# Layer 3's cross attention: one orientation of the likeness computed and the other turned on TensorE, scores two groups ahead, the division on ScalarE

### What does this kernel compute?

```python
def _L3_xattn_ref(X, C, sim_alpha, sim_beta):
    K = C.shape[1]
    sim = jax.nn.sigmoid(sim_beta + sim_alpha * jnp.einsum('bkd,btd->bkt', C, X))
    max_idx = jnp.argmax(sim, axis=1)
    mask = jax.nn.one_hot(max_idx, K, axis=1, dtype=sim.dtype)
    sim_out = sim * mask
    agg = jnp.einsum('bkt,btd->bkd', sim_out, X) + C
    denom = jnp.sum(mask, axis=-1, keepdims=True) + 1.0
    out_k = agg / denom
    out = jnp.einsum('bkt,bkd->btd', sim, out_k)
    return X + out
...
x = x + _L3_xattn_ref(_layernorm(x, axis=-1), ctx_1024, L3_xattn_sim_alpha, L3_xattn_sim_beta)
x = x + _L3_ffn_ref(_layernorm(x, axis=-1), ...)
```

### What was edited?

Only the orientation with tokens on the partitions is computed from the operands. After the sigmoid TensorE turns it into the other one with eight 64x64 matmuls against the identity (`flip`), into bank 3, and ScalarE copies it to a new tile. So exponential, addition and reciprocal work on 128x256 instead of 128x512. The likeness and the exponential run two groups ahead of the aggregation instead of one; the token turns of a group move behind the output matmuls of the group two before. ScalarE multiplies the aggregated rows by the inverse counts, in four operations of 128x128 with a scale for each partition, instead of VectorE in one of 128x512.

```diff
--- before.py
+++ after.py
@@ -2183,27 +2183,30 @@
     nc = k.nc
     layer_norm(k, k.x, k.h, "l3x_ln", add_to=k.x)
     with Stage(nc) as st:
...
         hg = st.sb("l3x_h_group", [D, 2, GW])
         tm = st.sb("l3x_token_major", [128, 2, 2, TPG, D])
-        sim = st.sb("l3x_sim", [128, 2, 2, TPG, S])
+        sim = st.sb("l3x_sim", [128, 2, TPG, S])
+        simf = st.sb("l3x_sim_flipped", [128, 2, TPG, S])
         pick = st.sb("l3x_pick", [128, 3, TPG, S])
         small = st.sb("l3x_small", [128, 3, TPG])
         okk = st.sb("l3x_rows", [128, TPG, D])
         ones = st.sb("l3x_ones", [128, 1])
         neg = st.sb("l3x_negated", [128, 2])
-        both = lambda par: sim[:, par].rearrange("p a t s -> p (a t s)")
+        flat = lambda a, par: a[:, par].rearrange("p t s -> p (t s)")
+        quads = [(t, slice(b * 64, b * 64 + 64), b) for t in range(TPG) for b in range(2)]
 
         def turns(eng, step):
+
 
             with eng.Fori(0, G // 2 - 1) as it:
                 for par in range(2):
-                    step(it * 2 + par, par, False)
-            for par in range(2):
-                step(G - 2 + par, par, par == 1)
+                    step(it * 2 + par, par, True, True)
+            step(G - 2, 0, True, False)
+            step(G - 1, 1, False, False)
 
         with st.block() as block:
             @block.gpsimd
@@ -2216,74 +2219,104 @@
 
             @block.tensor
             def _(pe):
+                ident = k.w("c_ident")
+
                 def likeness(g):
-
                     pe.wait_ge(staged, count(g + 1))
                     pe.wait_ge(e_ready, count(g))
-                    for a in range(2):
-                        for t in range(TPG):
-                            for b in range(2):
-                                c = slice(t * 128 + b * 64, t * 128 + b * 64 + 64)
-                                m = nc.tensor.matmul(k.bank(2)[b * 64:b * 64 + 64, a * 256 + t * S:a * 256 + t * S + S],
-                                                     hg[:, a, c], hg[:, 1 - a, c])
+                    for t, rows, b in quads:
+                        c = slice(t * 128 + b * 64, t * 128 + b * 64 + 64)
+                        m = nc.tensor.matmul(k.bank(2)[rows, t * S:t * S + S], hg[:, 0, c], hg[:, 1, c])
                     m.then_inc(s_mm, 1)
+
+                def turn(a, t):
+                    return nc.tensor.transpose(k.bank(a)[:, t * D:t * D + D], hg[:, a, t * 128:t * 128 + 128], ident)
+
+                def turn_most(g):
                     pe.wait_ge(turned, count(g))
                     for a in range(2):
                         for t in range(TPG - a):
                             turn(a, t)
 
-                def turn(a, t):
-                    return nc.tensor.transpose(k.bank(a)[:, t * D:t * D + D], hg[:, a, t * 128:t * 128 + 128],
-                                               k.w("c_ident"))
-
-                def last_turn():
+                def turn_last():
                     turn(1, TPG - 1).then_inc(turn_mm, 1)
+
+                def flip(g, par):
+                    for t, rows, b in quads:
+                        m = nc.tensor.matmul(k.bank(3)[rows, t * S:t * S + S], sim[rows, par, t], ident[rows, rows])
+                    m.then_inc(flip_mm, 1)
 
                 pe.wait_ge(ones_set, count(1))
                 likeness(0)
-                last_turn()
-
-                def step(g, par, last):
-                    if not last:
-                        likeness(g + 1)
-
-
+                turn_most(0)
+                turn_last()
+                likeness(1)
+                pe.wait_ge(sim_ready, count(1))
+                flip(0, 0)
+                turn_most(1)
+
+                def step(g, par, next, later):
                     pe.wait_ge(turned, count(g + 1))
                     pe.wait_ge(x_done, count(g))
                     pe.wait_ge(chosen, count(g + 1))
-                    if not last:
-                        last_turn()
-                    for t in range(TPG):
-                        for b in range(2):
-                            rows = slice(b * 64, b * 64 + 64)
-                            nc.tensor.matmul(k.bank(4 + b)[rows, t * D:t * D + D], pick[rows, 2, t], tm[rows, par, 0, t])
-                            m = nc.tensor.matmul(k.bank(6 + b)[rows, t:t + 1], pick[rows, 1, t], ones[rows, :])
+                    if next:
+                        turn_last()
+                    for t, rows, b in quads:
+                        nc.tensor.matmul(k.bank(4 + b)[rows, t * D:t * D + D], pick[rows, 2, t], tm[rows, par, 0, t])
+                        m = nc.tensor.matmul(k.bank(6 + b)[rows, t:t + 1], pick[rows, 1, t], ones[rows, :])
                     m.then_inc(agg_mm, 1)
+                    if next:
+                        pe.wait_ge(sim_ready, count(g + 2))
+                        pe.wait_ge(flipped, count(g + 1))
+                    if later:
+                        likeness(g + 2)
+                    if next:
+                        flip(g + 1, 1 - par)
                     pe.wait_ge(ok_ready, count(g + 1))
-                    for t in range(TPG):
-                        for b in range(2):
-                            rows = slice(b * 64, b * 64 + 64)
-                            m = nc.tensor.matmul(k.bank(6 + b)[:, t * S:t * S + S], okk[rows, t], sim[rows, par, 1, t])
+                    for t, rows, b in quads:
+                        m = nc.tensor.matmul(k.bank(6 + b)[:, t * S:t * S + S], okk[rows, t], simf[rows, par, t])
                     m.then_inc(out_mm, 1)
+                    if later:
+                        turn_most(g + 2)
 
                 turns(pe, step)
 
             @block.scalar
             def _(act):
-                def exp_and_copy(g, par):
+                def exponential(g, par):
                     act.wait_ge(s_mm, count(g + 1))
-                    nc.scalar.activation(both(par), k.bank(2), ACT.Exp, scale=neg[:, 0:1], bias=neg[:, 1:2]).then_inc(e_ready, 1)
+                    nc.scalar.activation(flat(sim, par), k.bank(2, TPG * S), ACT.Exp, scale=neg[:, 0:1], bias=neg[:, 1:2]).then_inc(e_ready, 1)
+
+                def take_turned(g, par):
                     act.wait_ge(turn_mm, count(g + 1))
                     nc.scalar.copy(tm[:, par].rearrange("p a t d -> p (a t d)"), k.ps[:, 0:1024]).then_inc(turned, 1)
 
+                def take_flipped(g, par):
+                    act.wait_ge(flip_mm, count(g + 1))
+                    nc.scalar.copy(flat(simf, par), k.bank(3, TPG * S)).then_inc(flipped, 1)
+
                 nc.scalar.preload_act_table(ACT.Exp)
                 act.wait_ge(ab, count(1))
-                exp_and_copy(0, 0)
-
-                def step(g, par, last):
-                    if not last:
+                exponential(0, 0)
+                take_turned(0, 0)
+                exponential(1, 1)
+                take_flipped(0, 0)
+                take_turned(1, 1)
+
+                def step(g, par, next, later):
+                    if later:
                         act.wait_ge(chosen, count(g + 1))
-                        exp_and_copy(g + 1, 1 - par)
+                        act.wait_ge(flip_mm, count(g + 1))
+                        exponential(g + 2, par)
+                    if next:
+                        act.wait_ge(out_mm, count(g))
+                        take_flipped(g + 1, 1 - par)
+                    act.wait_ge(inverted, count(g + 1))
+                    for t in range(TPG):
+                        m = nc.scalar.activation(okk[:, t], okk[:, t], ACT.Copy, scale=small[:, 2, t:t + 1])
+                    m.then_inc(ok_ready, 1)
+                    if later:
+                        take_turned(g + 2, par)
 
                 turns(act, step)
 
@@ -2296,43 +2329,38 @@
 
                 def sigmoid(g, par):
                     dve.wait_ge(e_ready, count(g + 1))
-                    nc.vector.tensor_scalar(both(par), both(par), 1.0, None, ALU.add).then_inc(plus_one, 1)
+                    nc.vector.tensor_scalar(flat(sim, par), flat(sim, par), 1.0, None, ALU.add).then_inc(plus_one, 1)
                     dve.wait_ge(plus_one, count(g + 1))
-                    nc.vector.reciprocal(both(par), both(par)).then_inc(sim_ready, 1)
+                    nc.vector.reciprocal(flat(sim, par), flat(sim, par)).then_inc(sim_ready, 1)
 
...
                 sigmoid(0, 0)
                 choose(0, 0)
 
-                def step(g, par, last):
-                    if not last:
+                def step(g, par, next, later):
+                    if next:
                         sigmoid(g + 1, 1 - par)
-
                     dve.wait_ge(agg_mm, count(g + 1))
                     dve.wait_ge(turned, count(g + 1))
                     for b in range(2):
                         rows = slice(b * 64, b * 64 + 64)
-                        nc.vector.tensor_tensor(okk[rows].rearrange("p t d -> p (t d)"), k.bank(4 + b)[rows],
```

(29 more changed lines are left out.)

### What did one profiled run look like?

How to read it: one execution, slowest core, us unless ns; L and a number is a source line. 1 busy time by engine, 2 the same in 40 slices (tenths; PEclk the granted TensorE clock), 3 DMA queues, 4 the chain that set the end, 5 groups by cost and what they waited for, 6 DMA issues and landing times. The chain is left out here.

```text
span 2587.3 us, 45247 instructions
## 1 busy us (share of the span) xinstructions
PE 2201.0 (85%) x16226; PEld 1228.9 (47%) x16226; DVE 1542.3 (60%) x2066; ACT 1109.1 (43%) x1823; POOL 370.7 (14%) x336
## 2 busy tenths in 40 slices
PE   6998888896877988767888799999898768899999
PEld 3664335533664346435666444444363365344443
DVE  3986247765873353649999445555553485655555
ACT  4664455413763354446677322222554413322222
POOL 1440012010101001004555000000001201400000
PEclk7999899897997978878999799999998967999999
DMA  4000000055427300000000021111100000133333
GB/s 192 2 2 5 0 0 2 1 182 163 116 79 104 93 1 1 0 1 2 3 3 2 1 59 50 51 49 49 59 1 0 0 1 0 43 104 108 104 108 89
DMA packets 66383, 118.32 MB, mean 46 GB/s; under 512 B 23184, under 2 KB 23184, under 8 KB 65552
## 3 DMA queue, kind: packets, MB, share of 16 engines
q1 hardware_dynamic: 66256, 116.50, 15.5%
HBM read 97.01 MB, written 19.46 MB: 45 GB/s over the span
## 5 line engine op out<-in xcount | busy, mean ns | idle before, releaser
L930 PE MATMUL banks<-h_normed,weights_experts 128*128 (+1 forms) x512 | 264.2, 598 | 8.6 <-PEq L1087 8.6
L933 PE MATMUL banks<-h_normed,weights_experts 128*128 (+1 forms) x512 | 263.2, 596 | 0.0
L966 ACT ACTIVATE l3f_activated<-banks 128x512 f32<-128x512 f32 x128 | 76.5, 597 | 259.7 <-PE banks L930 259.7
L966 ACT ACTIVATE l2f_activated<-banks 128x512 f32<-128x512 f32 x128 | 76.4, 597 | 258.8 <-PE banks L930 258.8
L1010 DVE TENSOR_TENSOR l2f_multiplied<-l2f_activated,banks 128x512 f32<-128x512 f32 x128 | 87.8, 686 | 147.1 <-PE banks L933 147.1
L1010 DVE TENSOR_TENSOR l3f_multiplied<-l3f_activated,banks 128x512 f32<-128x512 f32 x128 | 87.9, 687 | 146.2 <-PE banks L933 146.2
L930 PEld LDWEIGHTS banks<-h_normed,weights_experts 128*128 128x128 f32 x512 | 97.9, 192 | 131.7 <-issue 131.7
L933 PEld LDWEIGHTS banks<-h_normed,weights_experts 128*128 128x128 f32 x512 | 98.0, 191 | 124.0 <-issue 124.0
L158 PE MATMUL banks<-x_residual,weights_first 128*128 128x512 f32 (+1 forms) x192 | 114.3, 706 | 37.8 <-DMA weights_first<-packed_first 11.5
L369 POOL TENSOR_TENSOR l2x_probs<-l2x_probs,l2x_small 128x1024 f32<-128x1024 f32 x64 | 121.7, 1903 | 138.8 <-DVE l2x_small L668 138.8
L939 PE MATMUL banks<-l2f_hidden,weights_experts 128*128 128x512 f32 x256 | 131.5, 595 | 5.4 <-DVE l2f_hidden L1017 5.4
(11 more groups left out here) (484 smaller groups left out, 4596.9 us busy)
## 6 DMA issues: line engine op xcount, KB each, us to landing
l3f_gates_spread<-l3f_gate_rows SPq DMA_DIRECT2D x128, 256.0 KB, 3.5
relative_scores<-l1r_rows SPq DMA_DIRECT2D x64, 256.0 KB, 3.9
l1x_rel<-relative_scores SPq DMA_DIRECT2D x64, 256.0 KB, 3.9
l2f_gates_spread<-l2f_gate_rows SPq DMA_DIRECT2D x64, 256.0 KB, 3.4
l1f_gates_spread<-l1f_gate_rows SPq DMA_DIRECT2D x64, 128.0 KB, 3.0
weights_shared<-packed_shared SPq DMA_DIRECT2D x1, 4255.0 KB, 23.6
l2k_toeplitz<-l2k_rows SPq DMA_DIRECT2D x2, 2048.0 KB, 23.2
weights_experts<-packed_l3f SPq DMA_DIRECT2D x1, 3472.0 KB, 10.9
```

The costliest lines, as they stand in the source:

```text
L930: m = nc.tensor.matmul(k.bank(i % 2), w1, hg)
L933: nc.tensor.matmul(k.bank(2 + i % 2), w3, hg).then_inc(rest_mm, 1)
L966: ins = nc.scalar.activation(a[:, i % 2], k.bank(i % 2), func)
```

### How fast was the old version?

| | us |
|---|---|
| time, median of 3 runs (lowest to highest) | 2582.14 (2580.97 to 2588.17) |
| profiled execution: its own time | 2589.13 |
| profiled execution: span | 2587.3 |
| PE busy over the span | 2201.0 (85%) |
| DVE busy | 1542.3 (60%) |
| ACT busy | 1109.1 (43%) |
| POOL busy | 370.7 (14%) |

### Faster or slower?

New time over old: 0.9955, so close to no change.

| | before | after |
|---|---|---|
| time, median (lowest to highest), us | 2584.08 (2580.97 to 2590.18), 5 runs | 2572.40 (2569.81 to 2576.69), 5 runs |
| ratio to before, 95% interval | | 0.9955 [0.9938, 0.9972] |
| span of the profiled execution, us | 2587.3 | 2572.3 |
| stage, from its first instruction to the last residual addition, us | 94.3 | 83.5 |

The kernel is 11.7 us faster by the medians. The two profiled executions lie further apart, 15.0 us by their spans: 10.8 us of this is in the stage that was changed, 1.3 us ahead of it and 2.9 us behind it. What lies outside the stage is not explained.

The account below looks back on a forecast made before the run. VectorE was taken to bound the stage: 4.1 us a group removed, 2.2 given back, 1.9 saved; eight groups give 15.2 us, with about 1 us at the start 16 of 2582, so 2566 us, range 2556 to 2577.

Parts of the forecast that it names:

- What bounds the stage before: Last stage ahead of the third layer's feed-forward: VectorE bounds it, busy 8.79 of 10.50 us, mostly idle for ScalarE's exponential.
- What is taken off VectorE, 4.1 us a group: Per group: reciprocal half 1.68 us, addition half 0.22, multiplication 0.69, wait for the exponential 1.56; 2.2 us given back.
- The two bounds of a turn, 7.0 us at full clock and 10.0 us at half: Changed loop, per group: the chain needs 10.0 us if TensorE's clock stays at 0.50; VectorE's 7.0 us at full clock.
- The mix of the two, 8.5 us: Changed loop: shorter TensorE idle stretches give a mix of both clock levels, 8.5 us a group, 1.9 us saved.
- The term of the sum: The loop's saving: eight groups times 1.9 us is 15.2 us.
- The start, 1 us: Start of the changed stage: the first group starts about 1 us sooner.
- The total: Whole kernel: 16 us saved of 2582, so 2566 us, range 2556 to 2577, chance of faster 0.82.
- ScalarE's division: On the loop: four short ScalarE multiplications instead of one operation, after ScalarE takes the turned likeness; VectorE loses 0.69 us.
- The halved reciprocal in the loop: VectorE's sigmoid, per group: half of the 3.35 us reciprocal removed, 1.68 us.
- The strongest way to the other side: Low clock throughout, with turning, copy and four divisions in series on the loop: 11.5 us a group, 2591 us.

### Why was the prediction right on the direction and the range, and wrong inside the sum?

The change made the kernel 11.7 us faster (2584.1 to 2572.4 us, ratio 0.9955 [0.9938, 0.9972]). The main cause of the gain and of its small size is the same: the scores run two groups ahead, the wait for the exponential is gone from the loop and the sigmoid is halved, which took VectorE's busy time in a turn of the loop (from one residual addition to the next) from 9.22 to 6.93 us; but a turn is now a chain in series through TensorE and ScalarE, and at TensorE's half clock (granted 0.50, the 1.2 GHz level) this chain is 10.2 to 10.45 us, hardly less than the 10.9 us of before. With idle matmuls put into TensorE's waiting time, and nothing else but the wait that guards their bank, the granted clock stayed at 1.00 (2.4 GHz) in six of seven turns, a turn took 7.1 to 7.6 us, and the kernel 2553.7 us.

- **What bounds the stage before.** The prediction named VectorE, with its wait for the exponential. Right: VectorE was busy 9.22 of 10.93 us, and most of the rest, 1.4 us, was that wait.
- **What is taken off VectorE, 4.1 us a group.** Right in its parts, a little too large in sum: the reciprocal went from 3353 to 1753 ns, the multiplication moved to ScalarE, and busy time in a turn fell by 2.3 us. The wait for the exponential went to nothing in the loop, but it had been 1.4 us a turn and not the 1.56 reckoned, since 3.5 of its 12.5 us fell in the first group. Together that is 3.7 us.
- **The two bounds of a turn, 7.0 us at full clock and 10.0 us at half.** Both near: measured 7.1 to 7.6 and 10.2 to 10.45 us.
- **The mix of the two, 8.5 us.** This is the step that failed. It put a turn midway between the two bounds, because TensorE's idle stretches would be shorter. The kernel before, with a mean clock of 0.66 in such a turn, was no sign of a mix in TensorE's work: for 2.1 us of the time at full clock TensorE only waited, and its output and likeness ran at 0.50. The idle stretches did get shorter: 2.1 us on average in front of the output (16.4 over eight groups) instead of 3.7 (29.3 over eight). But the clock did not follow: it was at 0.50 to 0.53 in the second to the fifth of seven turns, with TensorE busy up to 8.75 of 10.45 us, and only the first turn was at 1.00. The mean was 9.6 us a turn (66.95 over seven). The term of the sum was sized at 15.2 us and measured 6.5, half of it (3.3 us) from that one turn.
- **The start, 1 us.** Sized too small: from the stage's first instruction to the first residual addition it took 16.59 us instead of 20.87, 4.3 less. With VectorE's second half of the reciprocal put back it took 19.59, so 3.0 us of this are the halved reciprocal, which in the first groups nothing hides.
- **The total.** That it fell inside the range of 2556 to 2577 us is in part luck. The loop gave 8.7 us less than forecast, the start 3.3 us more and the rest of the kernel about 0.9; without the excess of the start alone the time would have been about 2575.7 us, near the upper edge.
- **ScalarE's division.** The prediction counted its four operations on the chain, in place of one, and that ScalarE copies the transposed likeness before it divides. It gave the queue no price. With VectorE dividing again a turn at half clock took 9.25 instead of 10.2 to 10.45 us, about 0.6 us of it the shorter operation and 0.5 us the place behind the copy, and the kernel took 2568.2 us. By the medians this part of the change costs about 4 us (4.9 us of the stage in the traces), and the look-ahead and the halved sigmoid together gain about 16 (2584.1 to 2568.2 us).
- **The halved reciprocal in the loop.** With VectorE's old load put back a turn at half clock was 10.55 to 10.59 us instead of 10.2 to 10.45; at full clock, with the idle matmuls in, 8.84 instead of 7.2 to 7.4. What it is worth depends on which engine is the bound, and that depends on TensorE's clock.
- **The strongest way to the other side,** the low clock throughout and 11.5 us a turn, had the right mechanism, a chain in series with the transposing, the copy and the divisions on it, but not its price: such turns took 10.45 us at most.

The Trainium skill, page "TensorE: Matmul & The Clock Gate", section "What's actually happening", says that the throttled clock is the default and that activity releases it. The traces agree in part. Several turns in a row at 1.00 came only with idle matmuls in TensorE's waiting time. But with VectorE dividing, TensorE was busy 8.68 of 9.25 us in a turn and the granted clock was 0.50 in three turns in a row. The kernel before, with eight idle matmuls a group, kept 10.6 to 10.9 us in four of its six full turns and took 2578.7 us, ratio 0.9987 [0.9968, 1.0006]; but there 2.1 to 3.5 us of TensorE's wait were left unfilled.

Open: what raises and lowers the clock in this loop. The runs show what a turn costs at either level, and not why the clock was 1.00 in the first turn of the changed kernel and 0.50 behind it. The look-ahead by two groups was not run by itself, so its share is known only as what the halved reciprocal and the division leave. With the token transposes moved into TensorE's gap, one execution had the seven turns 6.4 us shorter, but the median was 2570.1 us, within scatter of 2572.4; whether the order helps is not settled.

### What carries over to other kernels?

When a loop's bound moves from one engine to a chain through several, add up the chain at both of TensorE's clock levels and price the change at the slow one too, as shorter waits did not bring the fast one here. Taking work off an engine is worth its face value only where that engine is the bound: 1.6 us of VectorE were worth 0.1 to 0.4 us a turn at half clock and about 1.5 at full. Work moved to an idle engine joins that engine's queue: the four divisions took 0.6 us longer on ScalarE than on VectorE, and waited 0.5 us more for the copy ahead of them.

### What did the runs show of the hardware?

- The division of 128x512 takes VectorE 0.69 us in one operation; as four of 128x128 with a scale for each partition it takes ScalarE 1.28 us.
- In one execution of the changed kernel a turn of the loop took 7.63 us at a granted clock of 1.00 and 10.2 to 10.45 us at 0.50; the output's sixteen matmuls took 1.11 and 1.97 us.
- The granted clock was 0.50 in three turns in a row with TensorE busy 8.66 of 9.23 and 8.68 of 9.25 us in the last two of them, and 1.00 in six turns in which it was busy 4.2 to 6.25 of 7.1 to 7.6 us, five of them with six idle matmuls.
- A second reciprocal of 1.75 us on VectorE, which lengthened TensorE's wait for the sigmoid from 0.4 to 2.0 us, was followed by a fall of the clock from 1.00 in the second turn to 0.74 in the third and 0.57 in the fourth, though the idle matmuls were still there.
